# Second-norm rows and the values' bias on GpSimd in a fused cross-attention and expert kernel

## The chip, the core and the metric

The kernel runs on one core of a Trainium2 chip. The core has a matmul engine (TensorE, PE), three engines for elementwise work (VectorE, DVE; ScalarE, ACT; GpSimd, POOL) and SyncE (SP), which here only issues transfers. Each engine runs its own instruction stream in order and waits on semaphores for the others. The metric is the device time of one execution in microseconds; lower is better.

## What is computed

One transformer block on 16 sequences of 128 rows, 256 wide, 16 heads of 16. Cut to what matters here:

```python
x = x + xattn(layernorm(x), ctx, ctx, mask, ..., Wq, bq, Wk, bk, Wv, bv)   # softmax(q k^T / 4 + mask) (ctx Wv^T + bv)
x = x + ffn(layernorm(x), ...)   # a shared expert, and the best two of 12 experts by a router
```

Each row of a softmax sums to one, so the bias `bv` of the values reaches every output row of the attention as it is: adding it to the values, or adding it to the residual row `x`, is the same sum.

## The kernel before

**Tiling.** A tile is 128 rows of `x` (one sequence); `x_all` holds all 16 in SBUF. Attention runs over 8 pairs of sequences, p = 0 to 7: bodies 0 and 1 written out, a loop over bodies 2 to 5, bodies 6 and 7 written out (`each_pair`, L361). The shared expert, the routing (rank of each row in its expert) and the scatter of the normalised rows into expert order follow and partly overlap; then 43 slots of 128 sorted rows go through their experts, and at the end the results are gathered back.

**What sets the order.** No scheduler: each engine's stream is written by hand, and the waits are semaphores. So an engine that waits holds up all that is written behind the wait.

**One body p on PE** (`pair`, L697): first "r", the router's transposes (L521, called by `router`, L563) of `xn2p`, the rows of the second norm of pair p - 2; then the transposes of the attention output (L636), four transposes of probabilities (L618), between them the projections of keys and queries for the next pair, values times probabilities (L628), the scores of the second sequence (L601, L607, `scores(p, par, 1)`), and again L636 and L618 with the projection of the values for the next pair (`step`, "v", L550 to L559) between them. Its last matmul per sequence, L558, adds `bv`: `sel_v` picks the bias row out of a table. Then the router's logits (L572), the transposes of the first norm's rows `xn` (L521 into `ps_x`, "xT"), and the scores of the next pair (`next_scores`).

**The same body on DVE** (L1477): `norm` and `residual` of one sequence (L1364 to L1377), softmax maxima and shifts (L1343, L1350), splits of keys and queries, statistics of the first norm (L1244, L1250), then maximum, `norm`, shifts, `residual(p-1, 1)` whose last instruction L1382 gives mean and variance of the pair's rows (semaphore `ln2_var`), the logits, the split of "xT", and `ln2_apply(p - 1)` (L1385): it waits for the root and writes the rows, `(x - mean) * root`, with one `tensor_scalar` (L1390) for each sequence. Last is the maximum of the next pair's first scores.

**The same body on POOL** (L1955): split of the context (L1877, L1879), a piece of the shared expert's weight conversion, `normalise_x(p + 2)` (root of the first norm, L1834 and L1836, then the rows `xn` by L1888), then the root of the second norm for pair p - 1 (`rstd`, L1834 and L1836, waits for `ln2_var`), then a wait until DVE has written the rows.

**SP** saves `xn2p` to `xn2_all` (`save_xn2`), then loads the next context and fills buffers in HBM.

**Behind the pairs on POOL** (L1974 to L2042): scatters of the rows of the first three tiles (L1949, two each), conversion of the first expert's first weight (`first_w1`: L1842, L1848) with the root of pair 6 behind its first subtraction, scatters of three tiles, the root of pair 7, scatters of the rest, the second weight, and then `expert(1)`. SP loads the first sorted rows only when all 32 scatters have landed (L495), and PE starts on them with `x_slot(0)` (L837).

Of the kernel before, what the change touches and what calls it, by code (L numbers as in the profile page):

```python
# [19 lines left out]
P = 128  # L20
# [36 lines left out]
def build(nc, x_d, ctx_d, pad_d, sub_d, wq_d, wk_d, wv_d, bias_d, bst_d, tab_d, ws1_d, ws2_d, w1_d,  # L57
# [100 lines left out]
    prob = [put(f"prob{i}", [P, 2, 4, P], f32, low) for i in range(3)]  # L158
    sel_v = put("sel_v", [P, P], f32r, low)
    ident_b = put("ident_b", [P, P], bf16, low)  # L160
# [90 lines left out]
    def sem(name):  # L251
# [4 lines left out]
        "ident_in", "const_in", "x_in", "x_next_in", "x_third_in", "x_rest_in", "ctx_in", "ctx_next_in",  # L256
        "wq_in", "wk_in", "wv_in"))
    bias_in, mask_in, pad_rest_in, zero_out, shared_in = map(sem, (
        "bias_in", "mask_in", "pad_rest_in", "zero_out", "shared_in"))
# [136 lines left out]
    with block:  # L396
# [3 lines left out]
        def _(sp):  # L400
            def load_ctx(pp):
# [15 lines left out]
            sp.dma_start(x_all[:, 4 * D:6 * D].rearrange("p (t d) -> p t d", d=D),  # L417
                         x_d[4 * P:6 * P, :].rearrange("(t p) d -> p t d", p=P)).then_inc(x_third_in, 16)
            sp.dma_start(pad_b[:, MASK_A * S:], pad_d[MASK_A * S:].partition_broadcast(P)).then_inc(pad_rest_in, 16)
            sp.dma_start(x_all[:, 6 * D:].rearrange("p (t d) -> p t d", d=D),  # L420
# [95 lines left out]
        def _(pe):  # L516
# [8 lines left out]
            def step(s, pp, par, idx, bank, first=False, parts=(0, 1)):  # L525
# [24 lines left out]
                else:  # L550
                    for b in parts:
                        n = 0
                        for t, w in ((cTh[par], wvh), (cTh[par], wvl), (cTl[par], wvh)):
                            for c in range(KC):
                                pe_.matmul(ps[:, b * D:(b + 1) * D], t[:, c, b * P:(b + 1) * P], w[:, c, :],
                                           start=n == 0, stop=False)
                                n += 1
                        last = pe_.matmul(ps[:, b * D:(b + 1) * D], sel_v[:, :], bias_tab[:, :],  # L558
                                          start=False, stop=True)  # L559
                if 1 in parts:  # L560
# [670 lines left out]
        def _(ve):  # L1231
# [31 lines left out]
            def tables():  # L1263

                ve.wait_ge(const_in, 16)
                for t, row, n in ((sel_v, V_ROW, P), (sel_s, SHARED_ROW, P), (sel_k, K_ROW, 256), (sel_q, Q_ROW, 256)):
                    vec.tensor_scalar(t[:, :], const[0:P, C_ROW:C_ROW + 1].broadcast_to([P, n]), float(row), None,
                                      ALU.is_equal)
                ve.wait_ge(bias_in, 16)
                vec.tensor_scalar(bias_cut[:, :], bias_raw[:, :], const[0:P, C_LOB:C_LOB + 1], None, ALU.mult)\  # L1270
                    .then_inc(bias_cut_done, 1)
                ve.wait_ge(bias_cut_done, 1)
                vec.tensor_tensor(bias_tab[:, :], bias_raw[:, :], bias_cut[:, :].bitcast(f32), ALU.subtract)\
                    .then_inc(bias_ready, 1)
# [95 lines left out]
            def residual(p, b):  # L1370

                ve.wait_ge(normed, p * 2 + b + 1)
                xs = x_all[:, bass.ds((p * 2 + b) * D, D)]
                vec.tensor_tensor(xs, xs, att[:, :], ALU.add).then_inc(added, 1)
                ve.wait_ge(added, p * 2 + b + 1)
                vec.memset(tick[:, :], 0.0)
                vec.bn_stats(bn2[:, b, :], xs).then_inc(nstep, 1)  # L1377
                if b == 1:
# [4 lines left out]
                    last.then_inc(ln2_var, 1)  # L1383

            def ln2_apply(q):  # L1385
                ve.wait_ge(ln2_rs, q + 1)
                if not (isinstance(q, int) and q == 0):
                    ve.wait_ge(xn2_saved, q * 16)
                for b in range(2):
                    last = vec.tensor_scalar(xn2p[:, b, :], x_all[:, bass.ds((q * 2 + b) * D, D)], mv2[:, b, 0:1],  # L1390
                                             rs2[:, b:b + 1], ALU.subtract, ALU.mult)
                last.then_inc(xn2_ready, 1)

# [83 lines left out]
            def pair(p, par, first, last):  # L1477
# [51 lines left out]
                put("xT", first)  # L1529
                if not first:  # L1530
                    ln2_apply(p - 1)
                if isinstance(p, int) and p == PAIRS - 2:
# [156 lines left out]

            ln2_apply(PAIRS - 2)  # L1690
            norm(PAIRS - 1, 0)
# [13 lines left out]
            chunk_gate(0, 3)  # L1705
            ln2_apply(PAIRS - 1)
            ve.wait_ge(xb_free, LAST_R + 3)
# [123 lines left out]
        def _(gp):  # L1831
# [49 lines left out]
            def normalise_x(q):  # L1881
# [5 lines left out]
                for b in range(2):  # L1887
                    last = pool.tensor_scalar(xn1[:, b, :], x_all[:, (2 * q + b) * D:(2 * q + b + 1) * D], mv1[:, b, 0:1],  # L1888
                                              rs1[:, b:b + 1], ALU.subtract, ALU.mult)
                last.then_inc(xn1_ready, 1)  # L1890

            def first_step(s, q):
# [13 lines left out]
            normalise_x(1)  # L1906
            split_ctx(1)

            shared_w1 = stage1[:, 0:W1S]
# [45 lines left out]
            for p in range(1, PAIRS - 1):  # L1955
# [13 lines left out]
                if p + 2 < PAIRS:  # L1969
                    normalise_x(p + 2)  # L1970
                rstd(ln2_var, ln2_rs, mv2, ve2, rs2, p - 1, pstep2)
                gp.wait_ge(xn2_ready, p)

# [4 lines left out]
            gp.wait_ge(xb_free, base_of(PAIRS - 1, False))  # L1978
            first_w1(lambda: rstd(ln2_var, ln2_rs, mv2, ve2, rs2, PAIRS - 2, pstep2))
            for t in range(3, 6):  # L1980
                scatter(t)
            rstd(ln2_var, ln2_rs, mv2, ve2, rs2, PAIRS - 1, pstep2)
            for t in range(6, 8):
# [179 lines left out]
```

## Time and profile before

| | |
|---|---|
| runs | 595.46, 595.92 and 760.7 us; median 595.92 |
| the profiled execution | 593.69 us, its span 591.6 us, mean granted clock of PE 0.976 |
| busy: PE, DVE, ACT, POOL | 551.9 (93%), 454.0 (77%), 254.9 (43%), 373.5 us (63%) |
| shares of the chain that ended last | PE 47%, POOL 17%, DVE 10%, issue 6%, DMA 2%, ACT 1% |

The attention pairs take the first 155 us or so, the shared expert's front part, routing and scatter run to about 217 us, the slots to about 532 us, the shared expert's back part to the end. In the rows further down the first number is the start in microseconds from the start of the span, the second the duration; a bracket at the end of a row says how long the engine had stood idle before it, and for whom. PE's ends are modelled, and consecutive matmuls overlap in them.

### The profile page before, as it was taken

What the parts mean: (1) busy time and instruction counts of PE and PEld (TensorE: products, weight loads), DVE (VectorE), ACT (ScalarE), POOL (GpSimd) and SP (SyncE); (2) the same over time, 40 slices, a digit from 0 to 9 for tenths busy, and PEclk for the clock granted to TensorE, in tenths of its full rate; (3) what the DMA queues carried; (4) which work ended last, traced back from release to release, by engine and by line L of the source; (5) the groups of instructions that cost most, each with busy time, mean ns of one, the idle gap of its engine ahead of it and who ended that gap; (6) DMA issues with size and microseconds to landing.
All of it is one profiled execution on the core that took longest, in us unless ns stands there. A gap on an engine that the chain in (4) does not pass through costs nothing.

```text
span 591.6 us, 13590 instructions
## 1 busy us (share of the span) xinstructions
PE 551.9 (93%) x4055; PEld 466.1 (79%) x4056; DVE 454.0 (77%) x1021; ACT 254.9 (43%) x540; POOL 373.5 (63%) x431
## 2 busy tenths in 40 slices
PE   7888999999797978999999999999999999999994
PEld 6776877778577867878878878788877888889994
DVE  5779999899797657777777777777777777775777
ACT  3456667576472313333333333333333333334332
POOL 4362554440597799999949857798892986511421
PEclk8989999999898979999999999999999999999998
DMA  8859977970113463664454552645744322311322
GB/s 287 307 207 378 350 283 256 357 305 20 65 36 116 160 214 113 230 242 163 168 198 149 190 196 98 223 153 174 253 146 137 120 71 71 106 54 38 99 90 80
DMA packets 49446, 102.06 MB, mean 173 GB/s; under 512 B 4736, under 2 KB 25344, under 8 KB 49408
## 3 DMA queue, kind: packets, MB, share of 16 engines
q1 hardware_dynamic: 38016, 51.96, 24.8%
q0 software_dynamic: 10976, 49.29, 24.1%
q8 instruction: 21, 0.34, 0.2%
q10 hardware_dynamic: 416, 0.33, 0.2%
q14 instruction: 17, 0.14, 0.1%
HBM read 58.70 MB, written 40.76 MB: 168 GB/s over the span
## 4 chain that ended last, share of the span: by engine, by line
PE 47%; POOL 17%; DVE 10%; issue 6%; DMA 2%; ACT 1%; DVEq 1%; POOLq 0%; ACTq 0%
PE ps_s L820 21%; PE ps_o L847 8%; POOL ring L1848 6%; PE ps_s L785 5%; PE ps_o L848 4%; POOL ring L1842 3%; PE ps_t L828 2%; POOL ring L1861 2%; POOL rows_in L1949 2%; DMA stage<-in_w 1%; DVE nmax L1343 1%; DVE prob L1350 1%; PE ps_x L837 1%; PE ps_s L828 1%; POOL ring L1857 1%
## 5 line engine op out<-in xcount | busy, mean ns | idle before, releaser
L820 PE MATMUL ps_s<-ring,xTh 128*128 (+1 forms) x516 | 151.9, 416 | 0.0
L1638 DVE TENSOR_TENSOR ag<-ps_s,up_bias 128x512 f32<-128x512 f32 x129 | 89.1, 691 | 19.2 <-PE ps_s L820 14.7
L820 PEld LDWEIGHTS ps_s<-ring,xTh 128*128 128x128 f32 x516 | 88.2, 190 | 11.4
L847 PE MATMUL ps_o<-ring,hTh 128*128 x258 | 95.2, 408 | 1.5 <-DVE hTl L1647 1.5
L1848 POOL TENSOR_TENSOR ring<-stage,ring 128x512 fp32r<-128x512 f32 x76 | 95.9, 1294 | 1.1
L1151 ACT ACTIVATE hTh<-ps_t 128x256 fp32r<-128x256 f32 x86 | 33.1, 385 | 110.9 <-PE ps_t L828 110.9
L820 PE MATMUL ps_s<-ring,xTl 128*128 (+1 forms) x258 | 80.7, 394 | 0.0
L848 PE MATMUL ps_o<-ring,hTl 128*128 x258 | 71.8, 278 | 0.0
L1143 ACT ACTIVATE ps_s<-ag 128x256 f32<-128x256 f32 x129 | 50.2, 389 | 43.4 <-DVE ag L1638 43.4
L1643 DVE TENSOR_TENSOR ag<-ag,ps_s 128x256 f32<-128x256 f32 x129 | 54.3, 421 | 16.0 <-ACT ps_s L1143 0.5
L2061 POOL DMA_INDIRECT gath<-rows_out,idx_out x32 | 31.5, 985 | 53.1 <-issue 29.4
L820 PEld LDWEIGHTS ps_s<-ring,xTl 128*128 128x128 f32 x258 | 48.7, 189 | 11.7
L847 PEld LDWEIGHTS ps_o<-ring,hTh 128*128 128x128 f32 x258 | 48.4, 188 | 11.5 <-issue 2.2
L1015 ACT ACTIVATE probT<-ps_t 128x512 f32<-128x512 f32 x64 | 38.1, 598 | 34.3 <-PE ps_t L618 34.0
L1861 POOL TENSOR_TENSOR ring<-stage,ring 128x512 fp32r<-128x512 f32 x40 | 50.7, 1293 | 1.2
L785 PE MATMUL ps_s<-xgh,ring 128*128 128x256 f32 x256 | 48.4, 296 | 0.4
L848 PEld LDWEIGHTS ps_o<-ring,hTl 128*128 128x128 f32 x258 | 48.7, 189 | 0.0
L1343 DVE TENSOR_REDUCE nmax<-ps_s 128x8 f32<-128x1024 f32 x32 | 39.1, 1223 | 8.5 <-PE ps_s L607 6.8
L1842 POOL TENSOR_SCALAR ring<-stage 128x512 fp32r<-128x512 f32 x76 | 45.0, 620 | 0.5 <-DMA stage<-in_w 0.2
L618 PE MATMUL ps_t<-const,prob 128*128 128x128 f32 x256 | 41.6, 291 | 3.4 <-DVE logits L1309 2.0
L1647 DVE TENSOR_TENSOR hTl<-ps_t,hTh 128x256 fp32r<-128x256 f32 x86 | 35.8, 416 | 9.2 <-ACT hTh L1151 5.0
L1659 DVE TENSOR_TENSOR y_lo<-ps_o,up_bias 128x256 f32<-128x256 f32 x43 | 18.3, 425 | 31.1 <-PE ps_o L848 31.1
(282 smaller groups left out, 1184.2 us busy)
## 6 DMA issues: line engine op xcount, KB each, us to landing
rows_in<-y_row SPq DMA_DIRECT2D x13, 2048.0 KB, 12.6
stage<-in_w POOLq DMA_DIRECT2D x12, 1536.0 KB, 6.8
up_bias<-in_bias POOLq DMA_DIRECT2D x12, 896.0 KB, 5.4
stage<-in_w POOLq DMA_DIRECT2D x12, 768.0 KB, 5.3
xrow<-rows_in SPq DMA_DIRECT2D x43, 128.0 KB, 2.8
rows_out<-y_row SPq DMA_DIRECT2D x43, 128.0 KB, 2.1
xn_all<-xn2p SPq DMA_DIRECT2D x8, 256.0 KB, 2.5
out<-x_all SPq DMA_DIRECT2D x16, 128.0 KB, 1.7
```

Of the source, the lines that this page charges most:

```text
L618: last = pe_.transpose(ps_t[:, bank, j * P:(j + 1) * P], prob[2 * odd + g // 2][:, g % 2, j, :], ident)
L785: last = pe_.matmul(ps_s[:, c, half * D:(half + 1) * D], weights(place, off + k * 2 * HS + half * D + col, P), x[:, k, :], start=n == 0, s ...
L820: last = pe_.matmul(ps_s[:, i, :], x[:, c, :], weights(place, off + c * 2 * HR + i * 2 * D, 2 * D), start=n == 0, stop=n == 5)
L847: pe_.matmul(ps_o[:, :], hTh[i][:, c, :], weights(place, a, 2 * D), start=i == 0 and c == 0, stop=False)
L848: last = pe_.matmul(ps_o[:, 0:D], hTl[i][:, c, :], weights(place, a, D), start=False, stop=i == PIECES - 1 and c == 1)
L1143: act.activation(ps_s[:, i, D:2 * D], ag[i][:, 1, :], ACT.Gelu).then_inc(gelu_done[i], 1)
L1343: vec.tensor_reduce(nmax[:, :, :], group_scores(n), AX.X, ALU.max, negate=True).then_inc(maxed, 1)
L1638: vec.tensor_tensor(ag[i][:, :, :].rearrange("p a n -> p (a n)"), ps_s[:, i, :], bias, ALU.add)\
L1643: vec.tensor_tensor(ag[i][:, 0, :], ag[i][:, 0, :], ps_s[:, i, D:2 * D], ALU.mult).then_inc(hid_done[i], 1)
L1842: last = pool.tensor_scalar(hi_ap[:, c:c + PIECE], src[:, c:c + PIECE], 1.0, 0.0, ALU.mult, ALU.add)
L1848: last = pool.tensor_tensor(lo_ap[:, c:c + PIECE], src[:, c:c + PIECE], hi_ap[:, c:c + PIECE].bitcast(f32), ALU.subtract)
L1861: last = pool.tensor_tensor(both[:, c:c + 2, 1, :], raw[:, c:c + 2, :], both[:, c:c + 2, 0, :].bitcast(f32), ALU.subtract)
```

## The change

Three edits. (1) DVE's `ln2_apply` is gone; POOL writes the rows of the second norm itself, in `normalise_rows`, behind its root, with two `tensor_scalar` of the same form. It waits for its own root, for the save of the rows before, and for PE's "r" transposes of the rows before (`router_step`), all because `xn2p` is one buffer. The semaphore `xn2_ready`, for which PE's "r" and SP's save wait, now comes from POOL. (2) The 16 matmuls L558 and the selector `sel_v` are gone; POOL adds `bv` to both residual rows of a pair with one `tensor_tensor` of 128x512 (`add_value_bias`), behind the pair's `xn` rows. (3) SP loads `bv`, spread over all partitions (128 KB), in front of the rest of the mask; `residual` on DVE waits for `biased`.

```diff
@@ PE, step
-                                pe_.matmul(ps[:, b * D:(b + 1) * D], t[:, c, b * P:(b + 1) * P], w[:, c, :],
-                                           start=n == 0, stop=False)
+                                last = pe_.matmul(ps[:, b * D:(b + 1) * D], t[:, c, b * P:(b + 1) * P], w[:, c, :],
+                                                  start=n == 0, stop=n == 5)
-                        last = pe_.matmul(ps[:, b * D:(b + 1) * D], sel_v[:, :], bias_tab[:, :],
-                                          start=False, stop=True)
@@ SP
+            sp.dma_start(bv[:, :], tab_d[V_ROW, :].partition_broadcast(P)).then_inc(bv_in, 16)
@@ DVE, residual
+                if b == 0:
+                    ve.wait_ge(biased, 2 if isinstance(p, int) and p == 0 else p + 1)
@@ DVE
-            def ln2_apply(q):
-                ve.wait_ge(ln2_rs, q + 1)
...
-                for b in range(2):
-                    last = vec.tensor_scalar(xn2p[:, b, :], x_all[:, bass.ds((q * 2 + b) * D, D)], mv2[:, b, 0:1],
-                                             rs2[:, b:b + 1], ALU.subtract, ALU.mult)
-                last.then_inc(xn2_ready, 1)
...
-                if not first:
-                    ln2_apply(p - 1)
...
-            ln2_apply(PAIRS - 2)
...
-            ln2_apply(PAIRS - 1)
@@ POOL, behind the rows of the first norm
+                add_value_bias(q)
+
+            def add_value_bias(q):
+                if q == 1:
+                    gp.wait_ge(bv_in, 16)
+                gp.wait_ge(xn1_ready, max(q, 1) + 1)
+                xs = x_all[:, q * 2 * D:(q + 1) * 2 * D].rearrange("p (t d) -> p t d", d=D)
+                pool.tensor_tensor(xs, xs, bv[:, :].rearrange("p (o d) -> p o d", o=1).broadcast_to([P, 2, D]), ALU.add)\
+                    .then_inc(biased, 1)
+
+            def normalise_rows(q):
+                rstd(ln2_var, ln2_rs, mv2, ve2, rs2, q, pstep2)
+                gp.wait_ge(ln2_rs, q + 1)
+                if q:
+                    gp.wait_ge(xn2_saved, q * 16)
+                    gp.wait_ge(xb_ready, router_step(q - 1) + 1)
+                for b in range(2):
+                    last = pool.tensor_scalar(xn2p[:, b, :], x_all[:, (q * 2 + b) * D:(q * 2 + b + 1) * D], mv2[:, b, 0:1],
+                                              rs2[:, b:b + 1], ALU.subtract, ALU.mult)
+                last.then_inc(xn2_ready, 1)
@@ POOL, loop over the pairs, and behind it
-                rstd(ln2_var, ln2_rs, mv2, ve2, rs2, p - 1, pstep2)
-                gp.wait_ge(xn2_ready, p)
+                normalise_rows(p - 1)
...
-            first_w1(lambda: rstd(ln2_var, ln2_rs, mv2, ve2, rs2, PAIRS - 2, pstep2))
+            first_w1(lambda: normalise_rows(PAIRS - 2))
...
-            rstd(ln2_var, ln2_rs, mv2, ve2, rs2, PAIRS - 1, pstep2)
+            normalise_rows(PAIRS - 1)
```

On POOL, in the loop over the pairs, body 3 stood like this before (`ve_63`, `rs_64` and `xn_136` belong to the first norm, `ve_67` and `rs_68` to the second, `cTh` and `cTl` to the context's split for the next body):

```order
L1834 TENSOR_TENSOR ve_63<-mv_62,eps 128x2
L1836 TENSOR_TENSOR rs_64<-ve_63,half 128x2
L1888 TENSOR_SCALAR xn_136<-x_all,mv_62,rs_64 128x256 x2
L1834 TENSOR_TENSOR ve_67<-mv_66,eps 128x2
L1836 TENSOR_TENSOR rs_68<-ve_67,half 128x2
L1877 TENSOR_SCALAR cTh_109<-c_raw 128x512
L1879 TENSOR_TENSOR cTl_111<-c_raw,cTh_109 128x512
```

The same place on POOL with the change (line numbers differ, since the file grew):

```order
L1823 TENSOR_TENSOR ve_63<-mv_62,eps 128x2
L1825 TENSOR_TENSOR rs_64<-ve_63,half 128x2
L1877 TENSOR_SCALAR xn_136<-x_all,mv_62,rs_64 128x256 x2
L1888 TENSOR_TENSOR x_all<-x_all,bv 128x512
L1823 TENSOR_TENSOR ve_67<-mv_66,eps 128x2
L1825 TENSOR_TENSOR rs_68<-ve_67,half 128x2
L1905 TENSOR_SCALAR xn2p<-x_all,mv_66,rs_68 128x256 x2
L1866 TENSOR_SCALAR cTh_109<-c_raw 128x512
L1868 TENSOR_TENSOR cTl_111<-c_raw,cTh_109 128x512
```

The bias add stands between the two norms, and the two row writes stand between the root and the context's split.

On DVE, the end of a body of the loop before, from the statistics of the second norm to the next maximum:

```order
L1382 BN_AGGR mv_66<-bn_65 128x2 x2
L1307 ISA
L1308 REGISTER_ALU
L1309 ISA
L1309 TENSOR_TENSOR logits<-ps_t,br 128x24
L1291 REGISTER_ALU
L1293 TENSOR_TENSOR xTl_108<-ps_x,xTh_107 128x512
L1388 REGISTER_ALU
L1390 TENSOR_SCALAR xn2p<-x_all,mv_66,rs_68 128x256 x2
L1340 REGISTER_ALU
L1343 TENSOR_REDUCE nmax<-ps_s 128x8
```

The same place on DVE with the change:

```order
L1384 BN_AGGR mv_66<-bn_65 128x2 x2
L1307 ISA
L1308 REGISTER_ALU
L1309 ISA
L1309 TENSOR_TENSOR logits<-ps_t,br 128x24
L1291 REGISTER_ALU
L1293 TENSOR_TENSOR xTl_108<-ps_x,xTh_107 128x512
L1340 REGISTER_ALU
L1343 TENSOR_REDUCE nmax<-ps_s 128x8
```

Only the two row writes, with the wait for the root in front of them, left this place; what stands ahead of them has not moved.

On POOL behind the pairs, inside the conversion of the first weight, before and then with the change, the root of pair 6 and of pair 7 and what stands around them:

```order
L1842 TENSOR_SCALAR ring<-stage_80 128x512 x6
L1848 TENSOR_TENSOR ring<-stage_80,ring 128x512
L1834 TENSOR_TENSOR ve_67<-mv_66,eps 128x2
L1836 TENSOR_TENSOR rs_68<-ve_67,half 128x2
L1848 TENSOR_TENSOR ring<-stage_80,ring 128x512 x5
L1949 DMA rows_in<-xn_all,idx_top 26624x256 x6
L1834 TENSOR_TENSOR ve_67<-mv_66,eps 128x2
```

```order
L1831 TENSOR_SCALAR ring<-stage_80 128x512 x6
L1837 TENSOR_TENSOR ring<-stage_80,ring 128x512
L1823 TENSOR_TENSOR ve_67<-mv_66,eps 128x2
L1825 TENSOR_TENSOR rs_68<-ve_67,half 128x2
L1905 TENSOR_SCALAR xn2p<-x_all,mv_66,rs_68 128x256 x2
L1837 TENSOR_TENSOR ring<-stage_80,ring 128x512 x5
L1967 DMA rows_in<-xn_all,idx_top 26624x256 x6
L1823 TENSOR_TENSOR ve_67<-mv_66,eps 128x2
```

Both times the two row writes come to stand behind the root, in front of conversions or scatters.

## Rows read from the trace of the kernel before

**Rows 1.** Timeline of PE: start, duration, line, operands, count, idle time and releaser.

```profile
57.98 0.66 PE L521 MATMUL ps_t<-const,xn2p 128*128 128x128 f32 x4 [0.56 <-DVE xn2p L1390]
...
90.40 0.63 PE L521 MATMUL ps_x<-const,xn 128*128 128x128 f32 x4
...
94.23 0.28 PE L607 MATMUL ps_s<-km_lo,q_hi 32*128 32x256 f32 x4
94.68 0.66 PE L521 MATMUL ps_t<-const,xn2p 128*128 128x128 f32 x4 [0.17 <-DVE xn2p L1390]
95.17 0.60 PE L636 MATMUL ps_o<-const,outT 128*128 128x128 f32 x4
...
132.48 0.63 PE L521 MATMUL ps_t<-const,xn2p 128*128 128x128 f32 x4 [0.28 <-DVE xn2p L1390]
```

**Rows 2.** Timeline of DVE around the second norm.

```profile
55.93 0.15 DVE L1382 BATCH_NORM_AGGREGATE mv<-bn 128x2 f32<-128x6 f32 x1
...
92.53 0.15 DVE L1382 BATCH_NORM_AGGREGATE mv<-bn 128x2 f32<-128x6 f32 x1
...
93.88 0.74 DVE L1390 TENSOR_SCALAR xn2p<-x_all,mv,rs 128x256 f32 x2 [0.34 <-POOL rs L1836]
...
95.81 0.26 DVE L1364 RECIPROCAL rden<-ps_o 128x16 f32<-128x16 f32 x1
...
110.84 0.15 DVE L1382 BATCH_NORM_AGGREGATE mv<-bn 128x2 f32<-128x6 f32 x1
...
149.25 0.15 DVE L1382 BATCH_NORM_AGGREGATE mv<-bn 128x2 f32<-128x6 f32 x1
```

**Rows 3.** Timeline of POOL in the loop over the pairs.

```profile
86.27 0.69 POOL L1836 TENSOR_TENSOR rs<-ve,half 128x2 f32<-128x2 f32 x1
87.06 2.43 POOL L1888 TENSOR_SCALAR xn<-x_all,mv,rs 128x256 f32<-128x256 f32 x2
92.76 0.19 POOL L1834 TENSOR_TENSOR ve<-mv,eps 128x2 f32<-128x2 f32 x1 [3.26 <-DVE mv L1382]
93.03 0.72 POOL L1836 TENSOR_TENSOR rs<-ve,half 128x2 f32<-128x2 f32 x1
98.38 0.62 POOL L1877 TENSOR_SCALAR cTh<-c_raw 128x512 fp32r<-128x512 f32 x1 [4.63 <-issue]
99.08 1.28 POOL L1879 TENSOR_TENSOR cTl<-c_raw,cTh 128x512 fp32r<-128x512 f32 x1
```

**Rows 4.** Timelines of PE and ACT, the first half of a values step.

```profile
87.45 0.28 PE L558 MATMUL ps_x<-bias_tab,sel_v 128*128 128x256 f32 x1
87.67 0.66 PE L618 MATMUL ps_t<-const,prob 128*128 128x128 f32 x4
...
87.02 0.60 ACT L1015 ACTIVATE probT<-ps_t 128x512 f32<-128x512 f32 x1 [1.02 <-PE ps_t L618]
```

**Rows 5.** Timelines of POOL and PE, from the scatter to the slots.

```profile
154.60 1.13 POOL L1949 DMA_INDIRECT rows_in<-xn_all,idx_top  x1 [4.10 <-DMA xn_all<-xn2p]
...
174.82 1.06 POOL L1949 DMA_INDIRECT rows_in<-xn_all,idx_top  x1 [0.17 <-issue]
...
208.39 0.96 POOL L1949 DMA_INDIRECT rows_in<-xn_all,idx_top  x1 [0.30 <-issue]
...
216.56 0.66 PE L837 MATMUL ps_x<-const,xrow 128*128 128x128 f32 x2 [3.87 <-issue]
```

**Rows 6.** SP's waits: for whom, microseconds in total, times, longest.

```profile
SPq L495 <- DMA rows_in<-xn_all,idx_top: 27.1, 1, 27.1
```

**Rows 7.** Timeline of PE, two earlier waits for POOL.

```profile
33.31 0.83 PE L521 MATMUL ps_x<-const,xn 128*128 128x128 f32 x4 [1.83 <-POOL xn L1888]
...
38.54 0.29 PE L607 MATMUL ps_s<-km_lo,q_hi 32*128 32x256 f32 x4
...
53.31 0.63 PE L521 MATMUL ps_x<-const,xn 128*128 128x128 f32 x4 [1.67 <-POOL xn L1888]
```

**Rows 8.** Windows: length, busy of PE, PEld, DVE, ACT, POOL; granted clock, DMA.

```profile
34.00:36.00 2.00, 2.00 (x27) 1.57 (x29) 1.46 (x2) 1.57 (x3) 1.11 (x1) 0.50 0.00 0
```

More of the change, by code:

```diff
@@ L158, in build @@
     prob = [put(f"prob{i}", [P, 2, 4, P], f32, low) for i in range(3)]
-    sel_v = put("sel_v", [P, P], f32r, low)
+    bv = put("bv", [P, D], f32, [offset_of["hTl2"]])
     ident_b = put("ident_b", [P, P], bf16, low)
@@ L257, in build @@
         "wq_in", "wk_in", "wv_in"))
+    bv_in, biased = sem("bv_in"), sem("biased")
     bias_in, mask_in, pad_rest_in, zero_out, shared_in = map(sem, (
@@ L1265, in tables @@
                 ve.wait_ge(const_in, 16)
-                for t, row, n in ((sel_v, V_ROW, P), (sel_s, SHARED_ROW, P), (sel_k, K_ROW, 256), (sel_q, Q_ROW, 256)):
+                for t, row, n in ((sel_s, SHARED_ROW, P), (sel_k, K_ROW, 256), (sel_q, Q_ROW, 256)):
                     vec.tensor_scalar(t[:, :], const[0:P, C_ROW:C_ROW + 1].broadcast_to([P, n]), float(row), None,
@@ L1383, in residual @@
                     last.then_inc(ln2_var, 1)
-            def ln2_apply(q):
-                ve.wait_ge(ln2_rs, q + 1)
-                if not (isinstance(q, int) and q == 0):
-                    ve.wait_ge(xn2_saved, q * 16)
-                for b in range(2):
-                    last = vec.tensor_scalar(xn2p[:, b, :], x_all[:, bass.ds((q * 2 + b) * D, D)], mv2[:, b, 0:1],
-                                             rs2[:, b:b + 1], ALU.subtract, ALU.mult)
-                last.then_inc(xn2_ready, 1)
             rank = const[:, C_RANK:C_RANK + E].rearrange("p (o e) -> p o e", o=1)
@@ L1890, in normalise_x, with router_step @@
                 last.then_inc(xn1_ready, 1)
+                add_value_bias(q)
[6 more added lines that the diff above has]
+                    .then_inc(biased, 1)
+            def router_step(q):
+                if q < PAIRS - 3:
+                    return index_of("r", q + 2, False, False)
+                return index_of("R", PAIRS - 2, False, False) if q == PAIRS - 3 else LAST_R
+            def normalise_rows(q):
[8 more added lines that the diff above has]
+                last.then_inc(xn2_ready, 1)
             def first_step(s, q):
@@ L1907, in _ @@
             split_ctx(1)
+            add_value_bias(0)
             shared_w1 = stage1[:, 0:W1S]
```

## The prediction

> **What bounds the kernel now.** I read the chain of waits first: GpSimd (POOL) holds 17% of it, nearly all behind the attention pairs. Then the timelines of one pair, engine by engine, since the change moves work between engines there. The reader is to see three things.
>
> In the pairs, PE and VectorE (DVE) run in lockstep, and neither has room at the seam of two pairs. PE's next pair begins with the router's transposes "r", which need the rows of the second norm. PE has just finished the scores at 94.51 (94.23 and 0.28) and starts "r" at 94.68, after 0.17 of waiting for DVE's rows [rows 1]. The other two "r" rows shown waited 0.56 and 0.28. So whatever makes these rows later makes PE later, at once and by the full amount.
>
> What is late then stays late. Behind "r" stand PE's transposes of the attention output (95.17, 0.60, so done at 95.77), and DVE's next reciprocal waits for them: it starts at 95.81 [rows 1, 2]. From there DVE works without a wait on others to the statistics of the next second norm, which end at 110.99 (110.84 and 0.15). From one "r" to the end of the next statistics is 110.99 - 94.68 = 16.31 us, a closed loop: "r", DVE's pair, statistics, root, rows, "r".
>
> Behind the pairs POOL is the bound. It starts the scatters at 154.60 and issues the last at 208.39, with gaps of 0.2 to 0.3 between [rows 5]. SyncE waits 27.1 us for the scatters to land [rows 6]; only then the first sorted rows are loaded, and PE, 3.87 us idle, starts the slots at 216.56. POOL's next weight conversions follow in its own stream. Whatever POOL gets more to do between 154 and 209, the slots start later by it.
>
> **The change part by part.**
>
> *The rows of the second norm, in the pairs.* Now: statistics end at 92.68, "r" starts at 94.68, 2.00 later [rows 1, 2]. With the change POOL does it all: 0.08 to its first instruction, which is at 92.76, root done at 93.75 (93.03 and 0.72), 0.10 from a root to the rows (86.27 and 0.69 is 86.96, and L1888 starts at 87.06), two row writes at 2.43 [rows 3], and 0.06 to PE (DVE's rows end at 94.62, "r" is at 94.68). Sum 3.66. The price of 2.43 is that of the very same instruction form, on the same engine, from the same `x_all`: L1888 writes the rows of the first norm. DVE took 0.74 for the two. So "r" comes 3.66 behind the statistics:
> - the first "r": statistics end at 56.08, so 59.74 in place of 57.98: +1.76;
> - then the loop takes 16.31 + 3.66 = 19.97 per pair. The five "r" of the bodies 2 to 6 now run from 57.98 to 132.48, 18.63 apart on average: 4 x 1.34 = +5.4.
>
> So the last "r", and with it the statistics that end at 149.40 [rows 2] and all behind them, are 7.1 later.
>
> [...] A context split, 128x512 with constants, does take only 0.62; but L1888, with its two scalars per row read from memory, takes 1.2 for half the size [rows 3]. The row is of the same form, so the row decides.
>
> *The same rows, behind the pairs.* Two of the eight row writes now stand in POOL's bound stretch, one inside the first weight's conversion, one between scatters: 2 x (0.10 + 2.43) = +5.1. DVE is relieved there, but it is not what POOL waits for.
>
> *What DVE gains.* 0.74 for the rows and 0.34 of waiting for the root, per pair [rows 2]. I cost it at nothing: DVE's time behind the statistics becomes a wait for PE's output transposes, which come behind "r". The far end, if DVE alone were the bound in all eight pairs, is -8 x 1.08 = -8.6.
>
> *The 16 bias matmuls on PE.* From L558 to the next transposes is 0.22, so at most 16 x 0.22 = -3.5. But those transposes start at 87.67, 0.05 behind the end of ScalarE's copy at 87.62 (87.02 and 0.60), whose buffer they reuse [rows 4]. Without L558 PE waits for that copy. And no values step lies on PE between "r" and the scores that DVE's statistics need. I take 0.
>
> *The bias adds on POOL.* Nearest row: the split L1879, 128x512 with two inputs, 1.28 [rows 3]. One per pair, behind the first norm's rows: 89.49 + 0.1 + 1.28 is 90.9, and POOL then idles until 92.76 (3.26 in that pair). Hidden, 0. Where POOL is later in a pair and that cover is gone, it costs up to 1.28 on the same loop, four times 5.1 at the most. What stands behind it, the context's split for the next pair, has 4.63 of idle time in front of it.
>
> *New waits.* DVE's residual waits for `biased`, set a pair or more ahead. POOL's row writes wait for their buffer (save and "r" of the rows before), free almost a pair earlier. SP's save, and behind it the load of the next context, come with the rows, some 1.7 later; the split they feed is needed only in the next body. The extra 128 KB load stands early in SP's queue, ahead of data needed much later. All 0.
>
> *The clock.* PE now waits 1.66 + 0.17, about 1.8, at each of five "r". [...] After a wait of 1.67, at 53.31, the transposes took 0.63 as at full clock: no fall. With waits between these two I take two falls in five: +2.8, with 0 and 5 x 1.41 = 7.1 as bounds.
>
> **Sum.** 7.1 + 5.1 + 2.8 = +15.0. Against the profiled execution's own 593.69 (span 591.6) that is 608.7. The median of the runs, 595.92, lies 2.2 above that execution, so for the median I expect 611.
>
> **The rivals.**
>
> *The rows come in time (not slower).* If POOL's two row writes together took less than 0.77 (the 2.00 that "r" has now, less the 1.23 of root and hand-overs), "r" would start no later than before. With two halves of a context split, 0.62, the waits at "r" (0.2 to 0.6, five times) shrink by about 1 and the tail pays 2 x 0.72 = 1.4: about 596. [...] For it: the 0.62 row. Against it: 2.43, stable in L1888.
>
> *Only the pairs pay.* If POOL's 5.1 behind the pairs were hidden, because something else held the slots, the sum would be 7.1 + 2.8, about 605. For it: PE's own front work ends only 3.9 before the slots start. Against it: that gap is idle, and SP's wait for the scatters.
>
> *The clock falls behind every wait,* or stays low for longer than in the row: 12.2 + 7.1 and more, about 617. [...] Against it: 1.67 did not.
>
> *The relief counts (faster).* Rows in time and DVE the sole bound: 595.9 - 8.6, about 587. Against it: PE's scores end at 94.51, so DVE's maximum could not start earlier anyway.
>
> **How the numbers follow.** Forecast (loop and tail pay, none to five falls as the row shows them, 608 to 615): 0.64. Rows in time: 0.08. Only the pairs: 0.12. Clock low throughout: 0.13. Relief: 0.03. The likeliest is the forecast: 611. The range from 603 to 618 takes in "only the pairs" and most of the clock's case, and leaves out some 0.15. About 2% is what a measurement of this kernel can tell from no change, here 607.8. Over it lie the forecast and the clock's case, less a little for the forecast's lower edge: 0.74 slower. The cases of the pairs alone and of rows in time are the same, with that edge: 0.23. Faster by over 2%: 0.03.
>
> **What would show it.** In the profile after: "r" waiting 1.5 to 2 us for POOL's row write in bodies 2 to 6, the "r" about 20 us apart; the two row writes at 2.4; the reciprocal on DVE with an idle time of about 1.8 for PE's output transposes; no shorter time between the transposes around a values step; the scatters starting at about 162 and the first slot at about 229; some stretches behind "r" with a granted clock of 0.5. Wrong I would be if the row writes took half of L1888's time, if PE were found idle elsewhere in the pair so that a late "r" is caught up, or if the slots started less than 10 us later.

## The result, and the profile after

The changed kernel takes 621.62 us (median), the kernel before 595.05 in the same comparison: a ratio of 1.0466, with an interval of 1.0436 to 1.0495. The forecast was 611, with a range of 603 to 618. The direction held, the size did not: about 26.6 us were added where 15.0 were expected. The profiled execution took 622.06 with a span of 620.2; its counterpart before had a span of 591.6. So the two traces to be compared lie 28.6 apart.

I go through the trace after in the order of the forecast's sum, to find the place where the 28.6 leave it. The page shows first that POOL has become busier (402.6 against 373.5 us of before) and PE's share has fallen to 90%. In the chain of the work that ended last POOL now has 8% where it had 17%.

```profile
PE 557.8 (90%) x4039; PEld 471.0 (76%) x4040; DVE 449.0 (72%) x1004; ACT 254.6 (41%) x540; POOL 402.6 (65%) x455
...
PE 68%; DVE 13%; POOL 8%; issue 8%; DMA 1%; ACT 1%; DVEq 1%; SPq 0%; POOLq 0%; ACTq 0%
```

The timeline of POOL after (start, duration, line, operands, count, idle time and releaser) answers to [rows 3, 5]: one pair's bias add, root and row writes, then the first and the last scatter.

```profile
71.88 2.43 POOL L1877 TENSOR_SCALAR xn<-x_all,mv,rs 128x256 f32<-128x256 f32 x2
74.40 1.27 POOL L1888 TENSOR_TENSOR x_all<-x_all,bv 128x512 f32<-128x512 f32 x1
77.00 0.19 POOL L1823 TENSOR_TENSOR ve<-mv,eps 128x2 f32<-128x2 f32 x1 [1.33 <-DVE mv L1384]
77.28 0.72 POOL L1825 TENSOR_TENSOR rs<-ve,half 128x2 f32<-128x2 f32 x1
78.10 2.43 POOL L1905 TENSOR_SCALAR xn2p<-x_all,mv,rs 128x256 f32<-128x256 f32 x2
...
164.53 1.13 POOL L1967 DMA_INDIRECT rows_in<-xn_all,idx_top  x1 [1.82 <-DVE idx_top L1441]
...
223.24 0.96 POOL L1967 DMA_INDIRECT rows_in<-xn_all,idx_top  x1 [0.30 <-issue]
```

The new row writes (L1905) take the 2.43 us that L1888 had before, and the bias add 1.27. The first scatter comes at 164.53 in place of 154.60 (+9.93), and from the first to the last it now is 58.71 in place of 53.79 (+4.92). The timeline of PE after answers to [rows 1, 5]: the five "r", the first slot, and two rows in the slots to which I come below.

```profile
59.16 0.65 PE L523 MATMUL ps_t<-const,xn2p 128*128 128x128 f32 x4 [2.31 <-POOL xn2p L1905]
...
80.67 0.63 PE L523 MATMUL ps_t<-const,xn2p 128*128 128x128 f32 x4 [1.83 <-POOL xn2p L1905]
...
100.61 1.02 PE L523 MATMUL ps_t<-const,xn2p 128*128 128x128 f32 x4 [1.81 <-POOL xn2p L1905]
...
122.15 0.63 PE L523 MATMUL ps_t<-const,xn2p 128*128 128x128 f32 x4 [1.91 <-POOL xn2p L1905]
...
142.18 0.63 PE L523 MATMUL ps_t<-const,xn2p 128*128 128x128 f32 x4 [1.92 <-POOL xn2p L1905]
...
231.83 0.66 PE L837 MATMUL ps_x<-const,xrow 128*128 128x128 f32 x2 [6.93 <-issue]
...
369.88 0.79 PE L847 MATMUL ps_o<-ring,hTh 128*128 x1 [7.13 <-DVE hTl L1638]
...
463.08 0.79 PE L847 MATMUL ps_o<-ring,hTh 128*128 x1 [4.41 <-DVE hTl L1638]
```

The last "r" is at 142.18 in place of 132.48, 9.70 later, and the first slot at 231.83 in place of 216.56, 15.27 later. **Up to here the forecast's 15.0 are what the trace shows.** The other 13.3 are lost behind it, in the slots, which the diff doesn't touch. The waits (for whom, microseconds in total, times, longest) name the place. After:

```profile
DVE hTl L1638 <- issue: 15.0, 3, 8.1
PE ps_o L847 <- DVE hTl L1638: 12.0, 3, 7.1
```

and the same two waits before, which did not stand among the rows ahead of the prediction:

```profile
DVE hTl L1647 <- issue: 4.2, 3, 1.5
PE ps_o L847 <- DVE hTl L1647: 1.5, 3, 0.6
```

"issue" is time in which the engine waited for nothing that the profile shows. DVE's timeline says where: three times, and each time at the first instruction of a turn of DVE's slot loop (three turns of 12 slots: one entry, two edges back). After, with the ends of the statistics and a reciprocal that answer to [rows 2] ahead of them:

```profile
76.78 0.15 DVE L1384 BATCH_NORM_AGGREGATE mv<-bn 128x2 f32<-128x6 f32 x1
...
81.77 0.26 DVE L1364 RECIPROCAL rden<-ps_o 128x16 f32<-128x16 f32 x1 [1.66 <-PE ps_o L636]
...
96.81 0.15 DVE L1384 BATCH_NORM_AGGREGATE mv<-bn 128x2 f32<-128x6 f32 x1
...
272.60 0.42 DVE L1638 TENSOR_TENSOR hTl<-ps_t,hTh 128x256 fp32r<-128x256 f32 x1 [1.52 <-issue]
...
366.91 0.42 DVE L1638 TENSOR_TENSOR hTl<-ps_t,hTh 128x256 fp32r<-128x256 f32 x1 [8.10 <-issue]
...
460.11 0.42 DVE L1638 TENSOR_TENSOR hTl<-ps_t,hTh 128x256 fp32r<-128x256 f32 x1 [5.39 <-issue]
```

and before:

```profile
257.32 0.42 DVE L1647 TENSOR_TENSOR hTl<-ps_t,hTh 128x256 fp32r<-128x256 f32 x1 [1.18 <-issue]
...
344.95 0.42 DVE L1647 TENSOR_TENSOR hTl<-ps_t,hTh 128x256 fp32r<-128x256 f32 x1 [1.45 <-issue]
...
432.57 0.42 DVE L1647 TENSOR_TENSOR hTl<-ps_t,hTh 128x256 fp32r<-128x256 f32 x1 [1.52 <-issue]
```

From the first turn to the third it is 460.11 - 272.60 = 187.51 us after and 175.25 before: 12.26 of the 13.3. The windows after (length, busy of PE, PEld, DVE, ACT, POOL; granted clock, DMA) show the first edge: for four microseconds neither PE nor ACT does anything, and over the next seven the granted clock is 0.51.

```profile
363.00:367.00 4.00, 0.00 (x0) 0.00 (x0) 0.09 (x1) 0.00 (x0) 1.25 (x2) 1.00 0.56 139
367.00:374.00 7.00, 4.12 (x14) 3.55 (x15) 4.39 (x10) 1.76 (x5) 0.00 (x0) 0.51 0.19 68
```

One line of the page changes beside it, one of the two DMA queues that carry instructions: 17 packets, 0.14 MB before; ten more after (queue, kind: packets, MB, share).

```profile
q14 instruction: 27, 0.22, 0.1%
```

The trace after has three of these packets in the 12 us around its first edge (the DMA view from 358 to 370 us; the first two start while DVE waits, at 362.4 and 364.9):

```profile
q14 instruction: 3, 0.02, 0.8%
```

The kernel before has none around its own first edge, from 340 to 352 us, and e1 below none from 354 to 366.

### The profile page after: what moved, and what is told of

Same layout as the page of the kernel before. It is cut to its first block, busy times and chain, and to the rows that moved or that the text cites. A ratio compares the mean times of both kernels' runs of the same rounds, so it can differ in the third digit from the quotient of the medians.

```text
span 620.2 us, 13574 instructions
## 1 busy us (share of the span) xinstructions
PE 557.8 (90%) x4039; PEld 471.0 (76%) x4040; DVE 449.0 (72%) x1004; ACT 254.6 (41%) x540; POOL 402.6 (65%) x455
## 4 chain that ended last, share of the span: by engine, by line
PE 68%; DVE 13%; POOL 8%; issue 8%; DMA 1%; ACT 1%; DVEq 1%; SPq 0%; POOLq 0%; ACTq 0%
PE ps_s L820 27%; PE ps_o L847 10%; PE ps_s L785 6%; PE ps_o L848 5%; POOL xn2p L1905 3%; PE ps_t L828 3%; DVE prob L1350 3%; DVE nmax L1343 3%; PE ps_t L618 2%; PE ps_x L837 1%; PE ps_s L828 1%; PE ps_x L545 1%; POOL rows_in L1967 1%; POOL ring L1837 1%; POOL rs L1825 1%
## 5 line engine op out<-in xcount | busy, mean ns | idle before, releaser
L847 PE MATMUL ps_o<-ring,hTh 128*128 x258 | 98.1, 417 | 12.0 <-DVE hTl L1638 12.0
L1629 DVE TENSOR_TENSOR ag<-ps_s,up_bias 128x512 f32<-128x512 f32 x129 | 89.2, 691 | 16.6 <-PE ps_s L820 13.3
L820 PEld LDWEIGHTS ps_s<-ring,xTh 128*128 128x128 f32 x516 | 88.4, 191 | 11.5
L847 PEld LDWEIGHTS ps_o<-ring,hTh 128*128 128x128 f32 x258 | 49.9, 193 | 22.5 <-issue 12.7
L848 PEld LDWEIGHTS ps_o<-ring,hTl 128*128 128x128 f32 x258 | 50.1, 194 | 0.0
L1650 DVE TENSOR_TENSOR y_lo<-ps_o,up_bias 128x256 f32<-128x256 f32 x43 | 18.3, 425 | 34.9 <-PE ps_o L848 34.9
```

The lines of the kernel that those rows point to most:

```text
L820: last = pe_.matmul(ps_s[:, i, :], x[:, c, :], weights(place, off + c * 2 * HR + i * 2 * D, 2 * D), start=n == 0, stop=n == 5)
L847: pe_.matmul(ps_o[:, :], hTh[i][:, c, :], weights(place, a, 2 * D), start=i == 0 and c == 0, stop=False)
L848: last = pe_.matmul(ps_o[:, 0:D], hTl[i][:, c, :], weights(place, a, D), start=False, stop=i == PIECES - 1 and c == 1)
L1629: vec.tensor_tensor(ag[i][:, :, :].rearrange("p a n -> p (a n)"), ps_s[:, i, :], bias, ALU.add)\
```

## The experiments

Two theories. **Place:** the change takes instructions out of DVE's program ahead of the slot loop; the loop's entry moves forward by 12 instructions (from DVE's instruction 581 to 569, counted in the two built programs), while the 317 instructions of the loop stay the same.
```profile
341.58 0.77 POOL L1928 DMA_DIRECT2D stage<-in_w  x1 [0.30 <-POOL ring L1848]
...
355.21 0.78 POOL L1948 DMA_DIRECT2D stage<-in_w  x1 [0.30 <-POOL ring L1839]
```

DVE's wait at the first edge begins 1.92 us behind that issue before (344.95 - 1.45 = 343.50), 1.96 in e1 and 1.93 after; only in the kernel after is it longer than 1.45 us. So the load alone makes no long wait. All ratios below are to the kernel before, on the same chip.

One correction ahead of the quoted expectations: their instruction numbers (728, 714, 842, 784, 856, and 549 or 288 for the loop) come from a count in which register operations that are fused into one instruction were counted again one by one. The right ones are 581, 569, 695, 637, 709, and 317 or 164. The instructions that the pads add (14, 114, 56, 128) are right.

### The loop's place

**e1.** The changed kernel, with this ahead of DVE's first `x_lo`:

```diff
+            for _ in range(28):
+                ve.wait_ge(const_in, 16)
             x_lo(0)
```

> The changed kernel with 28 waits on const_in (a semaphore that has long been reached), 14 instructions in DVE's program, put ahead of the first x_lo, where DVE is idle for 7.7 us. They put DVE's slot loop back at the place in its program at which it stands in the kernel before (its entry is DVE's instruction 728; in the changed kernel it is 714). [...]
Measured: 607.59 us, ratio 1.0199 (1.0160 to 1.0239). Adding 14 instructions makes the changed kernel some 14 us faster, though its first edge falls just as far behind the weight load. Of e1, DVE's timeline at the two edges:

```profile
358.62 0.42 DVE L1638 TENSOR_TENSOR hTl<-ps_t,hTh 128x256 fp32r<-128x256 f32 x1 [1.45 <-issue]
...
446.24 0.42 DVE L1638 TENSOR_TENSOR hTl<-ps_t,hTh 128x256 fp32r<-128x256 f32 x1 [1.56 <-issue]
```

PE's wait ahead of "r" in e1:

```profile
PE ps_t L523 <- POOL xn2p L1907: 10.8, 6, 2.9
```

The first and the last scatter in its timeline of POOL:

```profile
163.49 1.13 POOL L1969 DMA_INDIRECT rows_in<-xn_all,idx_top  x1 [1.82 <-DVE idx_top L1441]
...
222.36 0.96 POOL L1969 DMA_INDIRECT rows_in<-xn_all,idx_top  x1 [0.31 <-issue]
```

The first slot in its timeline of PE:

```profile
230.71 0.66 PE L837 MATMUL ps_x<-const,xrow 128*128 128x128 f32 x2 [6.70 <-issue]
```

And its queue of instructions:

```profile
q14 instruction: 17, 0.14, 0.1%
```

The waits at the edges are those of before, the ten packets are gone, and so are 15.0 us of the span (605.2). Of these, 1.7 lie ahead of the first turn (270.86 in e1, 272.60 after), 1.1 of them ahead of the first slot. What the change does by itself is what is left: the first slot 14.15 later, the span 13.6 longer than before.

**e2.** The kernel before, with the same lines and `range(228)`.

> The kernel before with 228 waits on const_in (114 instructions) at the same place, ahead of the first x_lo, where DVE is idle for 3.9 us. DVE's slot loop then stands at 842 in place of 728, which is the changed kernel's 714 modulo 128. PLACE: DVE waits 10 to 15 us at the loop's edges, the time is about 606 to 608 in place of 595. LOAD: 595 to 597 (the waits themselves cost at most a microsecond or two), the edges wait 1.5 us each.

Measured: 613.01 us, ratio 1.0288 (1.0242 to 1.0334). The kernel before, unchanged but for waits that are long fulfilled, gets the same stalls; DVE's timeline, with the instruction behind the pads first:

```profile
223.96 0.42 DVE L1652 TENSOR_TENSOR xTl<-ps_x,xTh 128x256 fp32r<-128x256 f32 x1 [10.99 <-issue]
...
356.89 0.42 DVE L1647 TENSOR_TENSOR hTl<-ps_t,hTh 128x256 fp32r<-128x256 f32 x1 [6.68 <-issue]
...
450.40 0.42 DVE L1647 TENSOR_TENSOR hTl<-ps_t,hTh 128x256 fp32r<-128x256 f32 x1 [3.96 <-issue]
```

The queue of instructions of e2:

```profile
q14 instruction: 28, 0.23, 0.1%
```

The total is 5 to 7 us above what I expected, because the 228 waits are not as cheap as I had put them: DVE goes through them until 223.96 where it had its next instruction at 217.67 before, and enters the loop 6.34 later (263.66). From the first turn to the third it is 186.74, 11.5 more than before.

**e3, e4.** The changed kernel and the one before, both with a loop of half the length:

```diff
-            VTURN = 12
+            VTURN = 6
```

> The changed kernel with DVE's slot loop of 6 tiles in place of 12 (288 instructions between its entry and its edge in place of 549; six turns, so five back edges). PLACE, where a body that is short enough stays loaded: no wait over 1.5 us at an edge, time 607 to 611. LOAD: edges that fall behind a weight load wait 5 to 8 us, as now, and there are more edges: 620 or more.

> The kernel before with DVE's slot loop of 6 tiles in place of 12 (five back edges). PLACE: edges of at most 1.5 us, of which PE sees 0.6 each: 594 to 597. LOAD: some of five edges fall behind a weight load, 600 or more. With the run of the changed kernel with the same loop it gives the cost of the change without the edges: by the prediction's sum 15 us.

Measured: 609.04 us (1.0241, 1.0194 to 1.0287) and 595.75 us (1.0014, 0.9989 to 1.0038). The edges of e3 wait 1.5 to 1.7 us, five of them, wherever a weight load lies; e4's wait 1.4 to 1.6; both have 16 packets in the instruction queue. With short edges on both sides the change costs 609.04 - 595.75 = 13.3.

Measured: e9 594.75 us (1.0020, 1.0003 to 1.0037), e10 602.26 us (1.0139, 1.0102 to 1.0175). e9 has edges of 1.45 and 1.53 and 18 packets, and lies 1 to 3 us below what I expected: its 56 instructions nearly fit into DVE's idle time (the next instruction comes 0.34 later than before, and the loop is entered at 256.93, no later). e10 pays for its pads as e2 does (it enters the loop at 266.03), and in the slots differs from it in the edges alone. Its timeline of DVE and its queue of instructions:

```profile
353.78 0.42 DVE L1647 TENSOR_TENSOR hTl<-ps_t,hTh 128x256 fp32r<-128x256 f32 x1 [1.48 <-issue]
...
441.62 0.42 DVE L1647 TENSOR_TENSOR hTl<-ps_t,hTh 128x256 fp32r<-128x256 f32 x1 [1.60 <-issue]
```

```profile
q14 instruction: 18, 0.15, 0.1%
```

Fourteen instructions between 695 and 709 make the difference: from the first turn to the third e10 takes 175.59 us and e2 186.74. (The medians lie 10.8 apart, but on two chips; by the ratios it is about 8.9.) All places together (the entry's number, what is left of it beyond a multiple of 128, the waits at the two edges, packets in the instruction queue):

| kernel | entry | beyond 128s | waits at the edges, us | packets |
|---|---|---|---|---|
| before | 581 | 69 | 1.45, 1.52 | 17 |
| after | 569 | 57 | 8.10, 5.39 | 27 |
| e1 | 583 | 71 | 1.45, 1.56 | 17 |
| e2 | 695 | 55 | 6.68, 3.96 | 28 |
| e5 (below) | 586 | 74 | 1.48, 1.55 | 18 |
| e9 | 637 | 125 | 1.45, 1.53 | 18 |
| e10 | 709 | 69 | 1.48, 1.60 | 18 |

e6, e7 and e8 below stand at 583 as e1 does. e10 lies exactly 128 behind the kernel before, e2 126 behind the kernel after. The raster was set up from the first rows, and held at two new places, e9 and e10.

### The parts of the change

The next three have the slot loop 2 to 5 instructions behind its old place.

**e5.** Only the bias part:

```diff
-                        last = pe_.matmul(ps[:, b * D:(b + 1) * D], sel_v[:, :], bias_tab[:, :],
-                                          start=False, stop=True)
...
+                pool.tensor_tensor(xs, xs, bv[:, :].rearrange("p (o d) -> p o d", o=1).broadcast_to([P, 2, D]), ALU.add)\
+                    .then_inc(biased, 1)
```

> Of the change only the second part: GpSimd adds the values' bias to the residual rows and the 16 matmuls of L558 are gone; the second norm's rows are written by DVE as in the kernel before. DVE's slot loop stands 3 instructions behind its place in the kernel before (731), within the part of the raster that e1 showed to be harmless. The prediction's steps: matmuls 0, bias adds hidden, 595 like before. Rival (PE gains from the matmuls that are gone): down to 3.5 us less, 591 to 592. Rival (the adds are not covered): up to 5 more, 600.

Measured: 596.56 us, ratio 1.0034 (1.0009 to 1.0059): 0.5 to 3.5 us slower, with nothing gained from the matmuls. The timeline of PE has one wait that before did not have, in the first body of the loop, where POOL's rows of the first norm now come behind a bias add:

```profile
72.70 0.65 PE L523 MATMUL ps_x<-const,xn 128*128 128x128 f32 x4 [0.53 <-POOL xn L1890]
```

The next "r" is 0.74 later than before (77.13 against 76.39), the first slot 0.77. So the adds are covered but for this one place. The middle of the interval, 2 us, is more than that; but e9, where nothing but waits in idle time was added, has a ratio of 1.0020, so most of it can't be told from no change.

**e6.** The changed kernel with the last two pairs' rows back on DVE:

```diff
+            ln2_apply(PAIRS - 2)
             norm(PAIRS - 1, 0)
...
+            ln2_apply(PAIRS - 1)
             ve.wait_ge(xb_free, LAST_R + 3)
...
-            first_w1(lambda: normalise_rows(PAIRS - 2))
+            first_w1(lambda: rstd(ln2_var, ln2_rs, mv2, ve2, rs2, PAIRS - 2, pstep2))
```

> The changed kernel with the rows of the last two pairs (those behind the attention pairs) back on DVE, and 16 waits that put DVE's slot loop at its place in the kernel before. What is left of the change is the row writes in the pairs and the bias. Prediction's terms: +7.1 for the loop and +2.8 for the clock, 605 beside 595. Rival (the two row writes behind the pairs cost nothing, so all of e1's 12.8 comes from the pairs): 607 to 608.

**e7.** The other half: the pairs' rows back on DVE, the last two pairs' rows on GpSimd.

```diff
+                if not first:
+                    ln2_apply(p - 1)
...
-                normalise_rows(p - 1)
+                rstd(ln2_var, ln2_rs, mv2, ve2, rs2, p - 1, pstep2)
+                gp.wait_ge(xn2_ready, p)
```

> The changed kernel with the rows of the pairs back on DVE, and only those of the last two pairs written by GpSimd (6 waits put DVE's slot loop at its place in the kernel before). Prediction's term: two row writes of 2.53 in GpSimd's bound stretch, +5.1, 600 beside 595. Rival (hidden behind PE's own front work): 595 to 596.

Measured: e6 605.03 us (1.0170, 1.0131 to 1.0210), e7 601.10 us (1.0105, 1.0070 to 1.0140). Their timelines of POOL, first and last scatter, e6:

```profile
165.97 1.13 POOL L1980 DMA_INDIRECT rows_in<-xn_all,idx_top  x1 [1.82 <-DVE idx_top L1450]
...
219.76 1.21 POOL L1980 DMA_INDIRECT rows_in<-xn_all,idx_top  x1 [0.30 <-issue]
```

and e7:

```profile
157.76 1.13 POOL L1980 DMA_INDIRECT rows_in<-xn_all,idx_top  x1 [4.10 <-DMA xn_all<-xn2p]
...
216.54 1.20 POOL L1980 DMA_INDIRECT rows_in<-xn_all,idx_top  x1 [0.31 <-issue]
```

From the first to the last scatter e6 takes 53.79, exactly what the kernel before takes, and e7 58.78, 4.99 more. The two terms stand apart as forecast: the pairs' rows make the scatters start late, the last two pairs' rows make them take longer. e7's own start is 3.2 late although DVE writes the pairs' rows there. In its windows the granted clock is 0.56 from 55 to 58 us and 0.57 from 112 to 116, where the kernel before has 1.00 in both; behind the first of these falls "r" is 1.35 later than before (96.03 against 94.68), behind the second 3.07 (117.12 against 114.05).

**e8.** The changed kernel of e1, PE's and ScalarE's "r" moved back in their programs:

```diff
-                    put("r")
                     out_transposes(prev - 1)
                     prob_transposes(prev, 1, 0)
+                    put("r")
```

> The changed kernel of e1 (slot loop at its old place), and PE issues the router's transposes r behind the output transposes and the first transposes of the probabilities, not ahead of them; ScalarE's copy of r likewise. In e1 PE waits 10.8 us in six places for GpSimd's rows ahead of r. The prediction's step was that a late r costs by what stands behind it on PE: the output transposes that DVE waits for. If that holds, some 1.2 us of PE's work now cover each wait: five waits of 1.8 shrink to about 0.6, the clock does not fall there, 607.6 less 5 x 1.2 and less 0 to 3 for the clock: 599 to 602. Rival (r itself is what is needed early, by the router or by ScalarE's copies behind it): 606 to 609.

Measured: 603.70 us, ratio 1.0155 (1.0119 to 1.0191): 3.9 below e1's median, which is from another chip, and about 2.6 by the ratios, whose intervals overlap. The traces agree on the sign, with the first slot at 226.09 in e8 and at 230.71 in e1. PE's wait ahead of "r" in e8, in the view of waits:

```profile
PE ps_t L523 <- POOL xn2p L1907: 5.9, 5, 1.6
```

And two of its "r", in the timeline of PE:

```profile
79.34 0.63 PE L523 MATMUL ps_t<-const,xn2p 128*128 128x128 f32 x4 [1.05 <-POOL xn2p L1907]
...
98.26 0.66 PE L523 MATMUL ps_t<-const,xn2p 128*128 128x128 f32 x4 [0.80 <-POOL xn2p L1907]
```

Covering the wait probably gains, as the step says, but less than expected: the waits are 0.8 to 1.2, not 0.6, and these two "r" are 18.9 apart, not the 18.3 of the same two before. What stands behind "r" now are the key projections, so a late "r" still delays PE; that this limits the gain was not tried. The loop is loosened, not opened.

**e11.** From e8 and the edges, a version meant to beat both kernels: the kernel before, with "r" moved as in e8 and all 36 slots of DVE's loop written out (`VTURN = 36`, a single turn).

> A version meant to beat both: the kernel before with r issued behind the output transposes and the first transposes of the probabilities (the edit of e8), and with DVE's 36 slots of the loop written out (one turn, no edge to go back over). Theory: the waits ahead of r (2.0 us in six places) go, and two of the three waits at the edges (PE sees 0.6 of each): 592 to 594 beside 595, a ratio of 0.995 to 0.998. Rival (code that runs straight on is fetched as it goes and stalls at every block, or r is wanted early): 596 or more.

Measured: 592.73 us, ratio 0.9983 (0.9966 to 0.9999). It is ahead of the changed kernel by nearly 29 us, and of the kernel before by about 1 us, the edge of what can be told. "r" no longer waits in the loop and no edge is left, but the first slot comes at 217.58, no earlier than before (216.56), as the scatters on POOL don't move (154.44 to 208.34, where before has 154.60 to 208.39). The 836 instructions of the 36 slots run straight on, and DVE's one wait "issue" in them is that at the entry, 0.95 at 257.57; the queue has 22 packets.

## Why the prediction was wrong

**The step that failed** is "*What DVE gains.* [...] I cost it at nothing", together with the reading that all behind the last statistics is simply "7.1 later" and nothing else changes there. What DVE loses is not only 0.74 us of work per pair but 12 instructions of its program ahead of the slot loop. That moved the loop to a place at which its edges wait 8.10 and 5.39 us (1.45 and 1.56 in e1) and ten more instruction packets come in (27 against 17 in e1). It costs 12.1 us between its first and third turn (187.51 after, 175.38 in e1), and about 1.1 more behind it (from the third turn to the end 160.1 after, 159.0 in e1), where PE comes out of its wait at a granted clock of 0.63 (463 to 467 us). None of the rivals had this. The cost, 13.2 in all, was in no term of the sum, which took the slots to be moved and not lengthened, and "some stretches behind 'r'" was where I looked for clock falls, not the slots.

Shown is that the place alone decides: with nothing added but waits, the edges go from 8.10 and 5.39 us to 1.45 and 1.56 (after and e1), and from 1.45 and 1.52 to 6.68 and 3.96 (before and e2). Shown is too that instruction packets come in where the edges are long: after, five start between the beginnings of the waits at the first edge and at the second, at 362.4, 364.9, 368.4, 406.1 and 443.9 us, and in e1 none. And places 128 (581 and 709) or nearly 128 apart (569 and 695) behave alike. Why a loop at 569 or 695 has these packets and one at 581 or 637 has not, the runs don't show; that the raster is 128 is not shown either, since 126 would fit the seven rows of the table as well. The numbers in e9's expectation are from the wrong count, but the distances between the places it compares are within two instructions of the right ones, and its forecast rested on these: edges of 1.5 us were expected, 1.45 and 1.53 were measured.

Why one edge waits longer than the other (8.10 and 5.39; 6.68 and 3.96 in e2) was not tried. In both kernels the longer wait begins 1.9 us behind the issue of a 1.5 MB weight load, and the shorter one more than a microsecond after the last weight load has ended (its queue is empty from 453.5 us on after, where the wait begins at 454.72, and from 445.1 in e2, where it begins at 446.44).
**The rest, point by point.**

- *"r" 3.66 behind the statistics.* 76.93 to 80.67 is 3.74. Right, as is the price of 2.43 for the row writes.
- *The first "r", +1.76.* 59.16 is 1.18 later than before.
- *The loop of 16.31 + 3.66.* From "r" at 80.67 to the end of the statistics at 96.96 is 16.29; "r" to "r" is 19.94 (80.67 to 100.61) and 20.03 (122.15 to 142.18), forecast 19.97.
- *Two falls of the clock in five, 1.41 each.* The 1.41 is what the stretch from 33.31 to 38.83, behind the wait of 1.83 in [rows 7], takes more than the same work in [rows 1]: 5.52 us, with a granted clock of 0.50 from 34 to 36 us [rows 8], against 4.11 (90.40 to 94.51, granted clock 1.00). It came to two falls, with a granted clock of 0.63 from 61 to 64 us and of 0.60 from 101 to 105: "r" to "r" is 21.51 (59.16 to 80.67) and 21.54 in the other two bodies, 1.5 more. So the last "r" is 9.70 later; 7.1 + 2.8 is 9.9. That it was two is in part luck: with the same edits in the pairs the last "r" stands at 141.15 in e1 and 139.38 in e3, 8.67 and 6.90 later than before.
- *Two row writes in POOL's bound stretch, 5.1.* 4.92 after, 5.08 in e1, 4.99 in e7. Right; SyncE's wait for the scatters to land is 27.1 as in [rows 6].
- *DVE's relief, nothing in the pairs.* DVE's reciprocal waits 1.66 for PE's output transposes, as forecast.
- *The 16 bias matmuls, nothing; the adds hidden.* Nothing gained: the transposes at 71.92 still come 0.05 behind the end of ScalarE's copy (71.27 and 0.60), as in [rows 4]. The adds are hidden but for 0.74 in the first body (e5); that part of the step missed by this much.
- *What it costs that "r" stands ahead of the output transposes.* e8 gets some 2.6 to 3.9 of it back by moving "r", so the step holds in kind.
- *The sum of 15.0.* 15.27 at the first slot; with the loop's place put back, 13.6 in span (e1) and 13.3 between e3 and e4.
- *The row of the same form decides.* The row writes take 2.43 for two on POOL, as the form of before had shown, and DVE took 0.74 for the same two.

## What to carry to other kernels

And a change whose parts cost what they should, but whose total does not, should be compared from one landmark to the next (last "r", first and last scatter, first slot, turns of the loop) until the stretch is found in which the difference grows.

## What was not expected of the hardware

That the same instructions in the same loop cost 12 us more or less by their place alone (12.1 between after and e1, 11.5 between e2 and the kernel before), and that a dozen instructions decide it (14 between e2 and e10), I had not expected.

Instructions that only wait for what has long happened are not free either: 228 such waits (114 instructions) held DVE until 223.96, at about 0.1 us per instruction (10.99 / 114; 11.67 / 128 in e10; at most 4.26 / 56 in e9; estimates that take in the idle time there, 3.9 before).

The clock's falls come and go between runs at one place of the program. In the pairs of e10 and e11 DVE writes the rows as before, yet the granted clock was 0.68 from 108 to 112 us there, where the kernel before had 1.00; one such fall makes "r" to "r" about 1.5 us longer (21.51 against 19.94 and 20.03 after). A difference of that size between two traces need not be the change's.
